# Windowed cross-attention: 16-query blocks against one 32-key span, with scores as 32x32 tiles on TensorE's diagonal

**Profile.** How to read it: one execution, slowest core, us unless ns; L and a number is a source line. 1 busy time by engine, 2 the same in 40 slices (tenths; PEclk the granted TensorE clock), 3 DMA queues, 4 the chain that set the end, 5 groups by cost and what they waited for, 6 DMA issues and landing times.

```text
span 509.4 us, 15130 instructions
## 1 busy us (share of the span) xinstructions
PE 333.6 (66%) x5380; PEld 267.9 (53%) x5380; DVE 446.3 (88%) x1108; ACT 356.6 (70%) x1063; POOL 139.1 (27%) x197
## 2 busy tenths in 40 slices
PE   2669878988988898998898877652022424000785
PEld 1456667766766776776676765552022323000785
DVE  6497999899998999899989996599999999999775
ACT  4578779779877977877987742367876565779500
POOL 1222423334242242233423122002022424220043
PEclk9598899899999999899989996655555555555778
DMA  4302312311330331232131110660000000000038
GB/s 146 86 9 82 89 49 83 110 40 72 107 86 23 105 86 46 81 90 62 62 107 48 35 55 23 172 179 0 1 0 1 0 0 0 0 0 1 1 90 242
DMA packets 23748, 31.48 MB, mean 62 GB/s; under 512 B 2720, under 2 KB 11168, under 8 KB 23712
## 3 DMA queue, kind: packets, MB, share of 16 engines
q1 hardware_dynamic: 23712, 31.00, 20.6%
HBM read 17.59 MB, written 8.39 MB: 51 GB/s over the span
## 4 chain that ended last, share of the span: by engine, by line
DVE 40%; PE 23%; ACT 15%; issue 14%; POOL 6%; DVEq 1%; DMA 0%; POOLq 0%; ACTq 0%; SPq 0%
DVE m L792 11%; DVE sums L786 6%; DVE negmax L647 6%; DVE prob_t L666 5%; PE o_ps L475 5%; PE s_ps L437 5%; ACT lns L976 5%; PE s_ps L572 3%; POOL xn L330 3%; PE a_ps L484 2%; PE a_ps L518 2%; ACT recs L981 2%; PE b_ps L525 2%; ACT k_bd L871 2%; DVE prob L652 2%
## 5 line engine op out<-in xcount | busy, mean ns | idle before, releaser
L437 PEld LDWEIGHTS s_ps<-k_bd,q_bd 128*128 128x128 f32 x512 | 90.6, 200 | 25.4 <-issue 25.2
L437 PE MATMUL s_ps<-k_bd,q_bd 128*128 128x192 f32 x512 | 99.0, 338 | 1.0 <-ACT s_ps L919 1.0
L792 DVE TENSOR_TENSOR m<-m,recs 128x80 f32<-128x80 f32 (+1 forms) x294 | 87.0, 323 | 4.9 <-ACT recs L981 4.5
L902 ACT ACTIVATE prob<-prob 128x768 f32<-128x768 f32 x64 | 54.4, 850 | 44.7 <-DVE prob L652 44.6
L976 ACT ACTIVATE lns<-sums 128x20 f32<-128x20 f32 (+1 forms) x294 | 59.2, 219 | 32.4 <-DVE sums L786 25.0
L666 DVE STREAM_TRANSPOSE prob_t<-prob 128x1024 f32<-128x1024 f32 x64 | 76.0, 1188 | 0.0
L647 DVE TENSOR_REDUCE negmax<-s_ps 128x16 f32<-128x768 f32 x64 | 60.0, 937 | 17.1 <-PE s_ps L437 16.9
L561 PE MATMUL s_ps<-z_all,gbd 128*128 (+1 forms) x112 | 27.0, 423 | 66.4 <-ACT z_all L996 55.7
L652 DVE TENSOR_TENSOR prob<-s_ps,negmax 128x768 f32<-128x768 f32 x64 | 61.3, 958 | 2.7
L561 PEld LDWEIGHTS s_ps<-z_all,gbd 128*128 128x128 f32 x112 | 23.8, 317 | 69.5 <-issue 58.6
L453 PE MATMUL o_ps<-v_bd,prob_t 128*32 128x36 f32 x4096 | 50.3, 201 | 14.1 <-DVE prob_t L666 12.9
(11 more groups left out here) (129 smaller groups left out, 534.7 us busy)
## 6 DMA issues: line engine op xcount, KB each, us to landing
v_bd<-v_t SPq DMA_DIRECT2D x64, 76.5 KB, 2.0
x_in<-x SPq DMA_DIRECT2D x16, 256.0 KB, 2.7
ctx_in<-ctx SPq DMA_DIRECT2D x16, 256.0 KB, 2.8
x_res<-x SPq DMA_DIRECT2D x16, 256.0 KB, 3.4
xn_scratch<-xn SPq DMA_DIRECT2D x16, 256.0 KB, 2.0
out<-z_all SPq DMA_DIRECT2D x16, 256.0 KB, 2.8
pick_sb<-pick SPq DMA_DIRECT2D x1, 259.0 KB, 4.7
w_sb<-w SPq DMA_DIRECT2D x1, 256.0 KB, 3.9
```

Of the source, the lines that this page charges most:

```text
L437: mm = pe.matmul(s_ps[n.b][:, h, e * V * KW:(e + 1) * V * KW], q_bd[s.b][:, tb].rearrange("p u t -> p (u t)"), k_bd[s.b][:, :, t0:t0 + KW] ...
L792: v.tensor_tensor(m4[:, g], m4[:, g], over(recs, g), ALU.mult).then_inc(mul[k], 1)
L902: a.activation(prob[n.b][:, :, 0:KW], prob[n.b][:, :, 0:KW], ACT.Exp, scale=SCALE).then_inc(ex, 1)
```

**Starting point.**

| | before |
|---|---|
| median of 3 runs | 508.75 us (508.07 to 509.01) |
| the profiled execution, its own time | 511.15 us |
| span of the profiled execution | 509.4 us |
| mean granted TensorE clock | 0.796 |
| busy share of the span: VectorE, ScalarE, TensorE, GpSimd | 88%, 70%, 66%, 27% |

**Reference program.**

```python
def _L0_xattn_ref(x, cond, Wq, bq, Wk, bk, Wv, bv, Wo, bo):     # x, cond: (32, 64, 512)
    q = _pointwise(Wq, bq, x); k = _pointwise(Wk, bk, cond); v = _pointwise(Wv, bv, cond)
    k = jnp.pad(k, ((0, 0), (0, 0), (8, 7))); v = jnp.pad(v, ((0, 0), (0, 0), (8, 7)))
    idx = jnp.arange(T)[:, None] + jnp.arange(16)[None, :]
    k_win = k[:, :, idx].reshape(B, H, hd, T, 16)               # H = 8 heads, hd = 8
    v_win = v[:, :, idx].reshape(B, H, hd, T, 16)
    dots = jnp.einsum('bhdt,bhdtw->bhtw', q.reshape(B, H, hd, T), k_win) * hd ** -0.5
    attn = jax.nn.softmax(dots, axis=-1)
    out = jnp.einsum('bhtw,bhdtw->bhdt', attn, v_win).reshape(B, C, T)
    return _pointwise(Wo, bo, out)

x = x + tanh(g_xattn) * _L0_xattn_ref(layernorm(x), ctx, ...)
x = x + tanh(g_ffn) * _L0_ffn_ref(layernorm(x), ...)            # logits, 50 Sinkhorn steps, mixing
```

**Patch.** Query blocks become 16 long instead of 32, so one block meets 31 keys, and one span of 32 keys holds them all, where 32 queries met a span of 48. A group still has 128 queries, now as 8 blocks, and its scores have 16 rows of 32 keys per partition, 512 elements in one PSUM bank instead of 768 in two; four such tiles are used in turn instead of two. The scores of a block are no longer one product with 128 rows and 128 columns of weights and 192 moving columns, but four products with 32x32 weights on the diagonal of the array and 64 moving columns each, all four into the same bank at different partitions. q and k need two masked copies each instead of four strips of q and four copies of k. The probabilities are transposed as plain 32x32 blocks without padding, 512 elements per partition instead of 1024. The products with v are as many as before (32 per group), each complete by itself, with 34 columns instead of 36; but the block-diagonal v is laid out by 12 DMAs for a pair instead of 4, and one output row now holds two heads, so the output that is copied, normalised and transposed is twice as wide, and the output projection is two accumulating products instead of one.

```diff
-U, V = 4, 4
-TB = 32
+U, V = 2, 2
+QD = P // 32
+TB = 16
 NTB = T // TB
-KW = 48
-NBLK = NTB + 1
-TP = NBLK * TB
-HW = HD + 1
+KW = 32
+NBLK = NTB // 2 + 1
+TP = NBLK * KW
+HW = U * HD + 1
 VW = V * HW
 PAIRS = B // 2
-GT = 4
+GT = 8
...
         v_t = [sb(f"v_t{b}", [P, NBLK, VW]) for b in range(2)]
-        v_bd = [sb(f"v_bd{b}", [P, U, NBLK, VW]) for b in range(2)]
+        v_bd = [sb(f"v_bd{b}", [P, QD, 2, NTB // 2, VW]) for b in range(2)]
...
-        prob = [sb(f"prob{b}", [P, GT * V, 2 * TB]) for b in range(2)]
-        prob_t = [sb(f"prob_t{b}", [P, 2, GT, P]) for b in range(2)]
-        rden = [sb(f"rden{b}", [P, GT, U]) for b in range(2)]
-        o_all = [sb(f"o_all{b}", [P, GT, U, HW]) for b in range(2)]
-        o_t = [sb(f"o_t{b}", [P, NTB * U, HD]) for b in range(2)]
-        o_c = [sb(f"o_c{b}", [P, T]) for b in range(2)]
+        prob = [sb(f"prob{b}", [P, GT * V, KW]) for b in range(2)]
+        prob_t = [sb(f"prob_t{b}", [P, GT, V, U * TB]) for b in range(2)]
+        rden = [sb(f"rden{b}", [P, GT, 2]) for b in range(2)]
+        o_all = [sb(f"o_all{b}", [P, GT, 2, HW]) for b in range(2)]
+        o_t = [sb(f"o_t{b}", [P, NTB * 2, U * HD]) for b in range(2)]
+        o_c = [sb(f"o_c{b}", [P, NTB, U, TB]) for b in range(2)]
...
-        s_ps = [pb(f"s_ps{b}", [P, 2, 512]) for b in range(2)]
+        s_ps = [pb(f"s_ps{k}", [P, GT * V, KW]) for k in range(NG)]
...
-                        for u in range(U):
-                            r = slice(TB * u, TB * u + TB)
-                            sp.dma_start(v_bd[s1.b][r, u, :, :], v_t[s1.b][r, :, :]).then_inc(vx[s1.b], 16)
+                        half = NTB // 2
+                        for a in range(QD):
+                            lo, mid, hi = 32 * a, 32 * a + TB, 32 * a + 2 * TB
+                            sp.dma_start(v_bd[s1.b][lo:hi, a, 0], v_t[s1.b][lo:hi, 0:half]).then_inc(vx[s1.b], 16)
+                            sp.dma_start(v_bd[s1.b][lo:mid, a, 1], v_t[s1.b][mid:hi, 0:half]).then_inc(vx[s1.b], 16)
+                            sp.dma_start(v_bd[s1.b][mid:hi, a, 1], v_t[s1.b][lo:mid, 1:half + 1]).then_inc(vx[s1.b], 16)
...
-                    first = n.step.fixed and n.n < 2
-                    if not first:
-                        pe.wait_ge(mk, n.n - 1)
-                    for h in range(2):
-                        if first:
-                            pe.matmul(s_ps[n.b][:, h, 0:2 * V * KW], ident_bf[:],
-                                      mask_bf[:].unsqueeze(1).broadcast_to([P, 2 * V, KW]),
-                                      start=True, stop=False, skip_group_check=True)
-                        for e in range(2):
-                            tb = n.g * GT + 2 * h + e
-                            t0 = tb * TB
-                            mm = pe.matmul(s_ps[n.b][:, h, e * V * KW:(e + 1) * V * KW],
-                                           q_bd[s.b][:, tb].rearrange("p u t -> p (u t)"),
-                                           k_bd[s.b][:, :, t0:t0 + KW], start=False, stop=(e == 1), skip_group_check=True)
+                    first = n.step.fixed and n.n < NG
+                    if first:
+                        pe.matmul(m_ps[n.g], ident_bf[:], mask_bf[:].unsqueeze(1).broadcast_to([P, GT * V, KW]),
+                                  start=True, stop=False, skip_group_check=True)
+                    else:
+                        pe.wait_ge(mk, n.n - (NG - 1))
+                        settle(pe)
+                    for e in range(GT):
+                        tb = n.g * GT + e
+                        for a in range(QD):
+                            r = slice(32 * a, 32 * a + 32)
+                            mm = pe.matmul(s_ps[n.g][r, e * V:(e + 1) * V, :],
+                                           q_bd[s.b][r, tb].rearrange("p u t -> p (u t)"),
+                                           k_bd[s.b][r, :, tb * TB:tb * TB + KW],
+                                           start=False, stop=(e == GT - 1), skip_group_check=True)
                     mm.then_inc(sc, 1)
...
                     for e in range(GT):
-                        for k in range(2):
+                        tb = n.g * GT + e
+                        for ah in range(2):
                             for h in range(V):
-                                r = slice(TB * h, TB * h + TB)
-                                mm = pe.matmul(o_ps[n.b][r, e * U * HW:(e + 1) * U * HW], prob_t[n.b][:, k, e, r],
-                                               v_bd[s.b][:, :, n.g * GT + e + k, h * HW:(h + 1) * HW],
-                                               start=(k == 0), stop=(k == 1))
+                                c = 32 * (2 * ah + h)
+                                mm = pe.matmul(o_ps[n.b][c:c + 32, e * 2 * HW:(e + 1) * 2 * HW].rearrange("p (a w) -> p a w", w=HW),
+                                               prob_t[n.b][:, e, h, :],
+                                               v_bd[s.b][:, 2 * ah:2 * ah + 2, tb % 2, tb // 2, h * HW:(h + 1) * HW],
+                                               start=True, stop=True)
                     mm.then_inc(pv, 1)
...
-                            pe.matmul(b_ps[:], w4_sb[:, 3, :], o_c[m1.b][:], start=True, stop=True).then_inc(wo, 1)
+                            for u in range(U):
+                                mm = pe.matmul(b_ps[:].rearrange("p (a t) -> p a t", t=TB), w5_sb[:, 3 + u, :], o_c[m1.b][:, :, u, :],
+                                               start=(u == 0), stop=(u == U - 1))
+                            mm.then_inc(wo, 1)
...
-                            v.transpose(o_c[m1.b][:], o_t[m1.b][:].rearrange("p a d -> p (a d)")).then_inc(oc, 1)
+                            v.transpose(o_c[m1.b][:].rearrange("p a u t -> p (a u t)"),
+                                        o_t[m1.b][:].rearrange("p a d -> p (a d)")).then_inc(oc, 1)
                         if n.exists():
-                            scores = s_ps[n.b][:, :, 0:2 * V * KW].rearrange("p h (a k) -> p h a k", k=KW)
                             v.wait_ge(sc, n.n + 1)
-                            v.tensor_reduce(negmax[n.b][:].rearrange("p (h a) -> p h a", h=2), scores,
-                                            AX.X, ALU.max, negate=True).then_inc(mx, 1)
+                            v.tensor_reduce(negmax[n.b][:], s_ps[n.g][:], AX.X, ALU.max, negate=True).then_inc(mx, 1)
                             v.wait_ge(mx, n.n + 1)
                             if n.at(-2).exists():
                                 v.wait_ge(tr, n.n - 1)
-                            v.tensor_tensor(prob[n.b][:, :, 0:KW].rearrange("p (h a) k -> p h a k", h=2), scores,
-                                            negmax[n.b][:].rearrange("p (h a) -> p h a", h=2).unsqueeze(3)
-                                            .broadcast_to([P, 2, 2 * V, KW]), ALU.add).then_inc(sub, 1)
+                            v.tensor_tensor(prob[n.b][:], s_ps[n.g][:], negmax[n.b][:].unsqueeze(2)
+                                            .broadcast_to([P, GT * V, KW]), ALU.add).then_inc(sub, 1)
...
-                            v.transpose(prob_t[m.b][:].rearrange("p k e (a t) -> p k (e a) t", t=TB),
-                                        prob[m.b][:].rearrange("p a (k s) -> p k a s", k=2)).then_inc(tr, 1)
+                            v.transpose(prob_t[m.b][:].rearrange("p e h t -> p (e h t)"),
+                                        prob[m.b][:].rearrange("p a k -> p (a k)")).then_inc(tr, 1)
...
-                            a.activation(prob[n.b][:, :, 0:KW], prob[n.b][:, :, 0:KW], ACT.Exp, scale=SCALE).then_inc(ex, 1)
+                            a.activation(prob[n.b][:], prob[n.b][:], ACT.Exp, scale=SCALE).then_inc(ex, 1)
...
-                        if n.exists() and n.at(2).exists():
-                            a.copy(s_ps[n.b][:, :, 0:2 * V * KW].rearrange("p h (a k) -> p h a k", k=KW),
-                                   consts_sb[:, K_MASK:K_MASK + KW].unsqueeze(1).unsqueeze(1)
-                                   .broadcast_to([P, 2, 2 * V, KW])).then_inc(mk, 1)
+                        if n.exists() and n.at(NG).exists():
+                            a.copy(s_ps[n.g][:], consts_sb[:, K_MASK:K_MASK + KW].unsqueeze(1)
+                                   .broadcast_to([P, GT * V, KW])).then_inc(mk, 1)
...
-                                ins = a.activation(q_bd[s1.b][r, :, u, :],
-                                                   a_ps[r, :].rearrange("p (a t) -> p a t", t=TB),
-                                                   ACT.Identity, bias=small_sb[r, C_BQ:C_BQ + 1])
+                                ins = a.activation(q_bd[s1.b][:, :, u, :], a_ps[:].rearrange("p (a t) -> p a t", t=TB),
+                                                   ACT.Identity, scale=side_mask[:, u:u + 1], bias=bq_side[:, u:u + 1])
...
-                            o = o_t[m.step.b][:, m.g * GT * U:(m.g + 1) * GT * U, :]
```

(108 more changed lines are left out.)

3 lines of the change are left out of this document (removed).

**Effect.** The kernel now needs 6.8% more time.

The changed kernel takes 548.57 us in the median of four runs (540.23 to 552.37), beside 508.41 us for the kernel before: slower by a ratio of 1.068 (95% interval 1.0585 to 1.078), which is about 543 us (1.068 x 508.41).

The account below looks back on a forecast made before the run. VectorE and TensorE were taken to bound the attention pipeline together, at about 18.1 us a pair. With TensorE alone the limit, about 15.7 us, 2.4 less over some 16 pairs, saves 38 us: 470 us, range 450 to 497.

Parts of the forecast that it names:

- TensorE stays at about 15 us: Attention pipeline, per pair: TensorE, from about 15.9 us, becomes the limit, with VectorE at about 12.8 us no longer beside it.
- the 64 score instructions: TensorE's scores: if diagonal tiles overlap, about 0.9 us a group instead of 1.46, 2.2 us less a pair.
- The extra DMAs have slack: Attention pipeline: the extra DMAs were said to have slack, and no time was counted for them.
- The rest of the sum: Remaining estimates for the attention pipeline, including VectorE at about 12.8 us a pair; Sinkhorn and mixing stay.
- VectorE's three operations: Per group: maximum and subtraction 0.66 us instead of 0.94 and 0.96, transpose 0.70 instead of 1.19; 4.2 us less a pair.
- the wider transpose: VectorE's transpose of o_t, doubled to 1024 elements, gives 0.5 us a pair back.
- the doubled output projection: On TensorE, the second product of the output projection adds about 1.0 us a pair.
- the wider normalising on GpSimd: GpSimd in the attention pipeline: the wider normalising has slack; no time was counted for it.
- The rival named: TensorE's four diagonal tiles, writing one PSUM bank, run serially: 4.5 us a group, about 690 us; slower had chance 0.12.

**Why the prediction was wrong.**

**The main cause: TensorE's instructions did not arrive in time.** The forecast was 470 us and the changed kernel takes about 543, against 508.4 for the kernel before. The scores became 32 products with 32x32 weights a group instead of 4. Each product takes two matmul instructions and two weight loads here, and so one round of TensorE's loop over two pairs grew from about 636 of each to 1,084 of each. With that TensorE stood idle at each jump back, for 3.9 to 5.5 us, with nothing that the profile shows left to wait for, and for shorter times elsewhere. Going back to 4 large products a group (which computes other scores), with the loop, the 12 DMAs and all other sizes of the change kept, took the time from about 543 to 480.7 us, below the 508.4 of the kernel before. The stretches at the jump come from the size of the program and not from the small tiles: with TensorE's program written out without the loop and every product kept the kernel took 514.9 us and had none of them, and the kernel before, which has no small tiles for its scores, given a loop body of four pairs, showed the same stretch at its one jump back (3.00 us, then 1.34 us) and took 511.1 us instead of 507.6. The Trainium skill, "Runtime: NRT & Kernel Launch", section "Instruction fetch mechanics", gives TensorE a memory for 2,048 instructions, refilled in blocks of 16 KiB (256 instructions), and says that a taken branch to a target outside of the current window of two pages has to fetch before it goes on. The traces agree on the stall, and fit the memory of 2,048 better than a window of two such blocks: rounds with about 1,270 matmuls and loads show no stretch at the jump, rounds with 2,168 or more do. The instruction queue moved 80 packets and 1.31 MB instead of 22 and 0.36.

The shorter stretches are the supply of instructions too: with the loop written out and 4 DMAs a pair, all 25 of them between 60 and 300 us (0.2 to 1.5 us, 15.0 us together) begin a multiple of 256 of TensorE's instructions after the one before, to within one. The same section calls the crossing of a block mostly hidden; where those stretches stand, it wasn't.

**The step that failed was "TensorE stays at about 15 us" a pair.** It priced the 64 score instructions by the array's time alone, 0.9 us a group, and took for granted that TensorE would be handed them. The array's time was off by little: 1.10 us a group where nothing disturbs it, 0.8 us more a pair. But a pair took some 23 us (46.7 us for one round of two in the profiled execution), where 15.7 had been forecast. With 4 DMAs a pair in each case, a round takes 40.8 us with the small products and 30.9 with the large; of the 9.9 us between them TensorE is idle for 6.9 (40.8 - 33.0 against 30.9 - 30.0) and busy 3.0 longer. Part of that is the lower clock: in the changed kernel, behind a stretch of 5.31 us at the jump, the granted clock was 0.55 in the mean over the next 8.2 us, near the lower of the two levels (1.2 GHz of 2.4), and a group's scores took 1.93 us instead of 1.10, as they also did with 4 DMAs.

**"The extra DMAs have slack" failed too.** The forecast put the 8 further DMAs of a pair at nothing. SyncE issues the 12 DMAs of a pair at about 0.59 us each, and the products with v wait for the last. Laying out only one side of v, with 4 DMAs (half of the data as well, and the products of odd blocks then read the half of the even ones), took about 12 us off the changed kernel (ratio to the kernel before 1.045 instead of 1.068), 24 us with TensorE's loop written out (514.9 to 490.8), and 18.0 us with few score instructions (480.7 to 462.7). In the last case the instruction queue is as small as in the kernel before, so those 18 us, 1.1 us for each of 16 pairs, are the layout's own; the products with v wait 0.7 to 1.1 us for it in most pairs there. In the other two the instructions also came sooner: with the loop kept, a stretch of up to 2.64 us in the middle of a group shrank to 0.5 to 0.75. Number of DMAs and number of bytes were not told apart.

**The rest of the sum was right.** VectorE's three operations take 0.69, 0.69 and 0.65 us where 0.66, 0.66 and 0.70 had been estimated, the wider transpose 1.24 us, the doubled output projection 0.8 to 0.9 us more, and the wider normalising on GpSimd had slack (0.62 us a group instead of 0.41, with GpSimd busy 79 of 280 us). Without the two causes (large products for the scores in place of the small ones, which computes other scores at the same sizes, and one side of v) the kernel took 462.7 us and 15.45 us a pair, where 470 us and 15.7 had been forecast, and TensorE, busy 30.0 of 30.9 us, is the limit as said. A little of that is luck: the granted clock there was 1.00 against 0.95 in the pipeline of the kernel before, a gain that the forecast did not count.

**The rival named, small tiles that run one after another, 4.5 us a group and 690 us, didn't happen**: four tiles on the diagonal, writing one PSUM bank at different partitions, ran 64 instructions in 1.10 us. The slower kernel was in the forecast with a chance of 0.12, but not for the reason that came true. The Trainium skill, "TensorEngine Tiling (Array Packing)", section "Restrictions and Gotchas", says that different row tiles cannot access one PSUM bank at the same time; this trace shows no such cost, and the measurement decides.

**Open:** of the 28 us between 490.8 us (loop written out, 4 DMAs, small products) and 462.7 us (large products), 15.0 of 240 us are idle stretches without a named releaser; the rest (slower clock behind them, 0.05 us a group for the tiles, 1.10 us against 1.05 with large products) wasn't separated. Nor was a version tried that keeps the small tiles in a loop body short enough to stay at hand.

**What to carry to other kernels.**

Cutting a product into small tiles multiplies instructions, and a loop body that just fitted may fit no longer: count the matmuls and loads of one round before and after, and look at the jump back for idle time whose releaser is only "issue", and at the instruction queue's packets. An engine's demand in busy time says nothing on whether its instructions and its data arrive: a queue that issues a few more DMAs one after another sets when the last one lands, and that is the one waited for. When all engines are less busy than before and the time is longer, read the idle time in front of the engine that the others wait for.

**What the runs showed of the hardware that was not expected.**

- In written-out code with 4 DMAs a pair all 25 idle stretches without a named releaser (60 to 300 us, 0.2 to 1.5 us each) began a multiple of 256 TensorE instructions after the one before, to within one; with 12 DMAs those in the same steps are up to 2.7 us long. The supply of instructions is a cost even without a jump.
- Idle time that the profile puts down to "issue" is not always the supply of instructions: with the loop written out and 12 DMAs a pair, 7.0 of 25 us ended 1.5 us behind the last issue of v's layout, out of step with the 256.
- Of the 12 issues of DMAs by SyncE for a pair two took 1.3 to 1.5 us instead of 0.59 (pairs at 200 and 219 us of the changed kernel); with few score instructions, and 22 packets instead of 80 in the instruction queue, all twelve of the pairs at 197 and 213 us took 0.52 to 0.60.
- GpSimd's addition to x_res was rewritten with the change, outside of the lines shown. Written as one operation, it took 1,566 ns for 512 elements; written as a multiplication by 1.0 and an addition it took 693 ns. No engine waited for it in either trace, and what makes the difference was not isolated.
